# One attention stage as a single stream of steps: exponentials of 2048 and 1024 columns, contexts and denominators by column tiles

## What was changed

A block's 1024-column tile is now the unit of one stream over all blocks. Three score slots lie side by side in one PSUM tensor; a step takes two tiles (slots 0 and 1) or one (slot 2), and its exponential covers 2048 or 1024 columns; a ring of six Et tiles takes them. Contexts run three steps behind the scores, across block ends. The two heads' contexts go to the two halves of one PSUM tile's partitions, by matmuls of 64 columns at column positions 0 and 64 of the array, and the same is done with a matrix of ones, which gives the denominators already spread over 64 partitions. VectorE takes their reciprocal and multiplies. V holds 128 columns for each pair of heads and key group, without the column of ones. Q is loaded by blocks into three buffers, and the weight chunks have two buffers in place of one. VectorE takes up rounding one block later and rounds what is left after the last block.

```diff
-        V_sb = mk(st_V, "V_sb", [128, NTT * VBLK], BF16, side="right")
+        V_sb = mk(st_V, "V_sb", [128, NP * NTT * 128], BF16, side="right")
...
-        Qp = [mk(st2, f"Qp{i}", [128, TQ], BF16) for i in range(2)]
-        Et = [mk(st2, f"Et{i}", [128, 1024], BF16) for i in range(4)]
-        rlA = mk(st2, "rlA", [1, 512], BF16)
-        rlB = mk(st2, "rlB", [1, 512], BF16)
-        rl_ln = mk(st2, "rl_ln", [1, 512])
-        rlbc = mk(st2, "rlbc", [64, 512])
-        wst_ = mk(st2, "wst_", [128, 1024])
-        wst = [wst_, wst_]
-
-        ps2_S = [mkp(st2, f"ps2_S{i}", [128, 1024]) for i in range(2)]
-        ps2_cA = mkp(st2, "ps2_cA", [VW, 512])
-        ps2_cB = mkp(st2, "ps2_cB", [VW, 512])
-        ps2_rl = mkp(st2, "ps2_rl", [64, 512])
-        ps2_m = mkp(st2, "ps2_m", [128, 8])
+        Qb = [mk(st2, f"Qb{i}", [128, 512], BF16) for i in range(3)]
+        ER = 6
+        Et = mk(st2, "Et", [128, ER * 1024], BF16)
+        rec = mk(st2, "rec", [128, 512])
+        wst = [mk(st2, f"wst{i}", [128, 1024]) for i in range(2)]
+        ones64 = mk(st2, "ones64", [128, 64], BF16)
+
+        ps2_S = mkp(st2, "ps2_S", [128, 3072])
+        ps2_c = mkp(st2, "ps2_c", [128, 512])
+        ps2_d = mkp(st2, "ps2_d", [128, 512])
...
+        PIT = NTBQ * NTT
+
+
+
+        STEPS = []
+        STEP_OF = []
+        while len(STEP_OF) < NIT:
+            it = len(STEP_OF)
+            n = 2 if it % 3 == 0 and (it + 1) % PIT else 1
+            STEP_OF += [len(STEPS)] * n
+            STEPS.append((it, n))
+        LAST_STEP = {b: STEP_OF[b * NTT + NTT - 1] for b in range(NBLK)}
...
+            for blk in range(NBLK):
+                m, qh = blk // NTBQ, blk % NTBQ
+                if qh == 0:
+                    if m >= 2:
+                        e.wait_ge(SM["pSC"], STEP_OF[(m - 1) * PIT - 1] + 1)
+                    e.dma_start(out=Kp[m % 2][:], in_=kscr[m]
+                                ).then_inc(SM[f"dK{m % 2}"], 16)
+                if blk >= 3:
+                    e.wait_ge(SM["pSC"], LAST_STEP[blk - 3] + 1)
+                e.dma_start(out=Qb[blk % 3][:],
+                            in_=qscr[m, :, qh * 512:(qh + 1) * 512]
+                            ).then_inc(SM[f"dQ{blk % 3}"], 16)
...
+
+            def scores(s):
+                first, n = STEPS[s]
+                if first + n > 3:
+                    e.wait_ge(SM["aEX"], STEP_OF[first + n - 4] + 1)
+                last = None
+                for it in range(first, first + n):
+                    blk, j = it // NTT, it % NTT
+                    m = blk // NTBQ
+                    if j == 0:
+                        if blk % NTBQ == 0:
+                            e.wait_ge(SM[f"dK{m % 2}"], 16 * (m // 2 + 1))
+                        e.wait_ge(SM[f"dQ{blk % 3}"], 16 * (blk // 3 + 1))
+                    for h in range(2):
+                        rows = slice(64 * h, 64 * h + 64)
+                        o = (it % 3) * 1024 + h * 512
+                        last = e.matmul(
+                            ps2_S[:, o:o + 512],
+                            Kp[m % 2][rows, j * 128:(j + 1) * 128],
+                            Qb[blk % 3][rows, :],
+                            start=True, stop=True, tile_position=(64 * h, 0),
+                            skip_group_check=True)
+                last.then_inc(SM["pSC"], 1)
+
+            def weight_totals():
+                e.wait_ge(SM["vW1"], 64)
+                e.matmul(ps2_c[:, 0:2], ones_ff[:], wsum[:],
+                         start=True, stop=True,
+                         skip_group_check=True).then_inc(SM["pMS"], 1)
+                e.wait_ge(SM["vMS"], 4)
+
+            def context(s):
+                first, n = STEPS[s]
+                e.wait_ge(SM["aEX"], s + 1)
+                for it in range(first, first + n):
+                    blk, j = it // NTT, it % NTT
+                    m = blk // NTBQ
+                    if j == 0 and blk >= 1:
+                        e.wait_ge(SM["vEV"], blk)
+                        if blk == 17:
+                            weight_totals()
+                    o = (it % ER) * 1024
+                    v = (m * NTT + j) * 128
+                    for h in range(2):
+                        e.matmul(ps2_c[64 * h:64 * h + 64, :],
+                                 V_sb[:, v + 64 * h:v + 64 * h + 64],
+                                 Et[:, o + 512 * h:o + 512 * h + 512],
+                                 start=(j == 0), stop=(j == NTT - 1),
+                                 tile_position=(0, 64 * h),
                                  skip_group_check=True)
...
+                    last = None
+                    for h in range(2):
+                        last = e.matmul(ps2_d[64 * h:64 * h + 64, :],
+                                        ones64[:],
+                                        Et[:, o + 512 * h:o + 512 * h + 512],
+                                        start=(j == 0), stop=(j == NTT - 1),
+                                        tile_position=(0, 64 * h),
+                                        skip_group_check=True)
+                    last.then_inc(SM["pAV"], 1)
+
+            for s in range(len(STEPS)):
+                scores(s)
+                if s >= 3:
+                    context(s - 3)
+            for s in range(len(STEPS) - 3, len(STEPS)):
+                context(s)
 
         @block.scalar
         def _(e):
             e.wait_ge(SM["vMS"], 3)
...
+            for s, (it, n) in enumerate(STEPS):
+                m = it // PIT
+                e.wait_ge(SM["pSC"], s + 1)
+                if it + n > ER:
+                    e.wait_ge(SM["pAV"], it + n - ER)
+                e.activation(
+                    Et[:, (it % ER) * 1024:(it % ER + n) * 1024],
+                    ps2_S[:, (it % 3) * 1024:(it % 3 + n) * 1024],
+                    AF.Exp, bias=negG[:, m:m + 1],
+                    scale=1.0).then_inc(SM["aEX"], 1)
...
+                if blk == 17:
                     e.wait_ge(SM["pMS"], 2)
...
+                    e.tensor_scalar(wabs[:], ps2_c[:, 0:2], 1.0 / (D * FF),
                                     1e-5, ALU.mult, ALU.max)
...
+                    e.drain().then_inc(SM["vMS"], 1)
                     e.reciprocal(winv[:], wabs[:])
                     e.tensor_scalar(a1c[:], wabs[:, 0:1], 1.0 / 127.0, None,
                                     ALU.mult)
                     e.tensor_scalar(a2c[:], wabs[:, 1:2], 1.0 / 127.0, None,
                                     ALU.mult)
                     e.drain()
...
+                e.wait_ge(SM["pAV"], NTT * (blk + 1))
+                e.reciprocal(rec[:], ps2_d[:])
+                e.drain()
                 e.tensor_tensor(
...
+                    ctx_fm[:, m * TQ + qh * 512:m * TQ + (qh + 1) * 512],
+                    ps2_c[:], rec[:], ALU.mult)
                 e.drain().then_inc(SM["vEV"], 1)
                 for _ in range(4):
                     if blk < 16 and n_sum < 64:
                         sum_chunk(n_sum)
                         n_sum += 1
...
+                    elif blk >= 17 and n_round < 64:
                         round_chunk(n_round)
                         n_round += 1
+            while n_round < 64:
+                round_chunk(n_round)
+                n_round += 1
```

More of the change, by code:

```diff
@@ L428, in _ @@
             e.memset(qmax[:], 0.0)
-            e.memset(
-                V_sb.ap().rearrange("p (j2 h w) -> p j2 h w", h=16, w=VW)
-                [:, :, :, 64:65], 1.0)
             e.drain()
@@ L438, in _ @@
                         vv = V_sb.ap().rearrange(
-                            "p (j2 h w) -> p j2 h w", h=16, w=VW)
+                            "p (m j w) -> p j m w", m=NP, w=128)
                         e.tensor_scalar(
-                            vv[:, j, :, 0:64],
+                            vv[:, j, :, :],
                             ps1_v[j % 2].ap().rearrange(
-                                "p (h w) -> p h w", w=64),
+                                "p (m w) -> p m w", w=128),
                             r_tm[:, j:j + 1], None, ALU.mult)
@@ L517, in build_nc @@
         winv = mk(st_all, "winv", [128, 2])
-        for _n in ["dWs0", "dWs1"]:
+        for _n in ["dWs0", "dWs1", "dK0", "dK1", "dQ0", "dQ1", "dQ2",
+                   "vON"]:
             SM[_n] = st_all.enter_context(nc.semaphore(_n))
@@ L524, in build_nc @@
         Kp = [mk(st2, f"Kp{i}", [128, S], BF16) for i in range(2)]
-        Qp = [mk(st2, f"Qp{i}", [128, TQ], BF16) for i in range(2)]
-        Et = [mk(st2, f"Et{i}", [128, 1024], BF16) for i in range(4)]
-        rlA = mk(st2, "rlA", [1, 512], BF16)
-        rlB = mk(st2, "rlB", [1, 512], BF16)
-        rl_ln = mk(st2, "rl_ln", [1, 512])
-        rlbc = mk(st2, "rlbc", [64, 512])
-        wst_ = mk(st2, "wst_", [128, 1024])
-        wst = [wst_, wst_]
-        ps2_S = [mkp(st2, f"ps2_S{i}", [128, 1024]) for i in range(2)]
-        ps2_cA = mkp(st2, "ps2_cA", [VW, 512])
```

(83 more changed lines are left out.)

## The program it belongs to

```python
x = x + attn(layernorm(x), Wq, Wk, Wv, Wo)
x = x + bitlinear_ffn(layernorm(x), w1, b1, w2, b2)   # 1024 -> 4096 -> 1024, gelu

# attn
q, k, v = (t.reshape(B, S, 16, 64) for t in (x @ Wq.T, x @ Wk.T, x @ Wv.T))
q, k = rope(q), rope(k)
scores = jnp.einsum('bhqd,bhkd->bhqk', q, k) / math.sqrt(64)
ctx = jnp.einsum('bhqk,bhkd->bhqd', jax.nn.softmax(scores, axis=-1), v)
return ctx.reshape(B, S, D) @ Wo.T
```

## Where the time went without the edit

| what | value |
| --- | --- |
| time, median of 3 runs | 2423.14 us (2421.04 to 2425.22) |
| profiled execution: its time; its span on the slowest core, core 4 | 2417.42 us; 2415.9 us |
| spans of the 8 cores | 2402.1 to 2415.9 us |
| core 4, 1000 to 1200 us: TensorE busy, ScalarE busy, VectorE busy | 168.29, 181.04, 41.49 us |
| the same stretch: mean granted TensorE clock | 0.90 |
| core 4, 1800 to 1860 us (between attention and the output projection): TensorE busy, ScalarE busy | 5.38, 0.00 us |

### Profiler output for the unedited kernel

How to read it: one execution, slowest core, us unless ns; L and a number is a source line. 1 busy time by engine, 2 the same in 40 slices (tenths; PEclk the granted TensorE clock), 3 DMA queues, 4 the chain that set the end, 5 groups by cost and what they waited for, 6 DMA issues and landing times.

```text
span 2415.9 us, 28831 instructions; the slowest of 8 cores (2402.1 to 2415.9 us)
## 1 busy us (share of the span) xinstructions
PE 2016.9 (83%) x8229; PEld 678.9 (28%) x8274; DVE 942.0 (39%) x1545; ACT 1569.0 (65%) x1933; POOL 206.5 (9%) x336
## 2 busy tenths in 40 slices
PE   4769999988888888888888888888862599999998
PEld 1223333332222222222222222222210244444443
DVE  2324444551122222212132322222232777777773
ACT  3401111128989889898989898898960466666664
POOL 3311011100000000000000000000000100000000
PEclk8679999998989889898989888898986799999999
DMA  9923233331121122211212112121214122223222
GB/s 169 129 35 69 48 59 69 78 81 61 53 80 51 62 70 70 70 62 51 80 53 79 53 53 88 44 69 43 65 52 140 31 71 66 66 75 79 70 62 62
DMA packets 152105, 167.10 MB, mean 69 GB/s; under 512 B 91920, under 2 KB 124816, under 8 KB 150544
## 3 DMA queue, kind: packets, MB, share of 16 engines
q0 software_dynamic: 46016, 96.49, 17.1%
q1 hardware_dynamic: 105936, 68.77, 9.6%
HBM read 152.63 MB, written 20.97 MB: 72 GB/s over the span
## 4 chain that ended last, share of the span: by engine, by line
ACT 34%; PE 33%; DVE 13%; issue 11%; DMA 5%; DVEq 2%; ACTq 1%; POOL 0%; SPq 0%; POOLq 0%
ACT Et L684 29%; PE ps_k L400 6%; PE ps_f L919 6%; PE ps_v L375 5%; PE ps_cA L619 3%; PE ps_S L654 3%; DVE hq L1067 3%; DMA xb<-x_fm 2%; PE ps_cB L625 2%; DVE hm L1037 1%; ACT h_sc L1150 1%; PE ps_f L934 1%; PE ps_k L407 1%; DMA wo_b<-woT 1%; PE ps_n L416 1%
## 5 line engine op out<-in xcount | busy, mean ns | idle before, releaser
L684 ACT ACTIVATE Et<-ps_S,negG 128x1024 bf16<-128x1024 f32 x1024 | 1047.6, 1173 | 86.4 <-PE ps_S L659 79.4
L654 PE MATMUL ps_S<-Qp,Kp 64*128 64x512 bf16 x1024 | 412.0, 407 | 119.8 <-ACT Et L684 72.0
L619 PE MATMUL ps_cA<-Et,V_sb 128*65 128x512 bf16 x1024 | 436.1, 426 | 43.9 <-DVEq L765 37.3
L659 PE MATMUL ps_S<-Qp,Kp 64*128 64x512 bf16 x1024 | 423.4, 419 | 0.0
L625 PE MATMUL ps_cB<-Et,V_sb 128*65 128x512 bf16 x1024 | 414.2, 404 | 0.0
L919 PE MATMUL ps_f<-w1q,q1fm 128*128 128x512 fp8e4 x1024 | 232.3, 386 | 41.4 <-ACTq L1141 28.9
L654 PEld LDWEIGHTS ps_S<-Qp,Kp 64*128 64x128 bf16 x1024 | 93.7, 94 | 595.3 <-issue 595.2
L488 ACT ACTIVATE ksq<-krot 128x512 bf16<-128x512 bf16 x96 | 60.5, 630 | 294.3 <-DVEq L456 294.3
L934 PE MATMUL ps_f<-w2q,q2fm 128*128 128x512 fp8e4 x1024 | 223.6, 379 | 3.1 <-DMA q2fm<-hq 3.1
L619 PEld LDWEIGHTS ps_cA<-Et,V_sb 128*65 128x65 bf16 x1024 | 113.2, 111 | 302.5 <-issue 295.9
L753 DVE COPY rlbc<-ps_rl 64x512 f32<-64x512 f32 x32 | 21.8, 683 | 408.9 <-PE ps_rl L636 408.9
(11 more groups left out here) (157 smaller groups left out, 1885.0 us busy)
## 6 DMA issues: line engine op xcount, KB each, us to landing
wst_<-w1T POOLq DMA_DIRECT2D x64, 512.0 KB, 4.1
wst_<-w2T POOLq DMA_DIRECT2D x64, 512.0 KB, 3.7
xb<-x_fm POOLq DMA_DIRECT2D x64, 128.0 KB, 9.8
xr<-x_fm POOLq DMA_DIRECT2D x64, 128.0 KB, 4.7
kscr<-krot SPq DMA_DIRECT2D x64, 128.0 KB, 1.9
Kp<-kscr SPq DMA_DIRECT2D x8, 1024.0 KB, 4.7
y<-x_tmq SPq DMA_DIRECT2D x16, 512.0 KB, 3.5
y<-y SPq DMA_DIRECT2D x16, 512.0 KB, 2.7
```

The source lines that it names most:

```text
L619: e.matmul(ps2_cA[:], V_sb[:, jj * VBLK + (2 * m) * VW: jj * VBLK + (2 * m) * VW + VW], Et[itp % 4][:, 0:512], start=(jj == 0), stop=(jj = ...
L654: e.matmul(ps2_S[it % 2][:, 0:512], Kp[m % 2][0:64, j * 128:(j + 1) * 128], Qp[m % 2][0:64, qh * 512:(qh + 1) * 512], start=True, stop=Tru ...
L659: e.matmul(ps2_S[it % 2][:, 512:1024], Kp[m % 2][64:128, j * 128:(j + 1) * 128], Qp[m % 2][64:128, qh * 512:(qh + 1) * 512], start=True, s ...
L684: e.activation(Et[it % 4][:], ps2_S[it % 2][:], AF.Exp, bias=negG[:, m:m + 1], scale=1.0).then_inc(SM["aEX"], 1)
```

## Measured

Change in run time: -3.9%.

The changed kernel takes 2328.64 us (2327.11 to 2329.1, 4 runs) against 2422.77 us, a ratio of 0.961 (95% interval 0.9593 to 0.9626): 94 us less, half of the 188 us that the forecast number stood for. In some executions the cores of a die run at a lower clock and take longer; all times here leave those executions out.

A forecast was written before the change was run, and what follows sets the result against it. It took ScalarE's exponentials to bound attention, except behind block ends, where TensorE does. It summed 190 + 33 - 32 to about 190 us less, gave back 0 to 100 us for the clock, and predicted 2235 us, 2170 to 2340 us.

The forecast's parts named there:

- the forecast number: Whole kernel: predicted 2235 us, about 190 us less before giving back for the clock; 0.86 for faster.
- ScalarE sets the pace: Attention stage: ScalarE's exponentials bound it at 0.96 to 0.99 us a tile, except behind each block's end, where TensorE does.
- column tiles overlap: TensorE in attention: paired contexts and denominators overlap as row tiles do, so a tile needs about 0.82 us.
- the way to the other side: Attention on TensorE: column tiles don't overlap, 1.32 us a tile, kernel about 2545 us; chance of slower 0.12.
- the wide exponential: ScalarE in attention: one fixed part of three exponentials goes, 0.05 to 0.15 us, saving 17 to 50 us over 1024 tiles.
- what a block's end still costs: Block ends: reciprocal and product take about 1.5 us, mostly covered; 1 us added per block, 32 us.
- waiting score steps: Block ends: two score steps run ahead and cover most of the about 1.5 us of reciprocal and product.
- 190 us removed: Block ends: some 6 us per block go there before the change, which removes most of 32 x 6 = 190 us.
- a clock that still falls: Behind some block ends: TensorE's clock still falls, giving back 0 to 100 us of the gain.

## Review

### Why the prediction was right in its direction and took twice the gain

**The main cause of the outcome.** The change took 94 us off, and more than that, 133 us, stayed behind in one wait. At each block's end VectorE takes a reciprocal of 128x512 denominators out of PSUM, which lasts 3.36 us, and then a product of 0.69 us. Only then may TensorE write the next block's first context, since contexts and denominators have one PSUM tile each. TensorE stands still for 4.4 us, and ScalarE, which sets the stage's pace, pauses about 5 us (152.7 us over 30 block ends). With two copies to SBUF of 0.7 us each in front, and TensorE released behind them, the kernel took 2195.9 us in place of 2328.6 us; with the reciprocal taken twice it took 2444.8 us.

**Right: ScalarE sets the pace, and column tiles overlap.** The forecast put a tile at 0.82 us on TensorE, below ScalarE's 0.96 to 0.99 us. Three tiles take 2.87 us, 0.957 us each, with TensorE waiting 0.41 us for ScalarE before a wide step; its own work is 2.46 us, 0.82 us a tile, as forecast. A pair of context matmuls on the two column halves takes 0.41 us together at full clock, and the pair of denominators starts 0.24 us behind it. So the way to the other side, that the halves run one after another, did not come. The Trainium skill ("TensorEngine Tiling (Array Packing)", Theoretical Speedup) gives up to two times for a dimension of at most 64; the trace agrees, with 434 us busy for 2048 context matmuls of 419 ns, the two of a pair together.

**Right in size as a pace: the wide exponential.** The forecast gave 17 to 50 us; the paces, 0.997 against 0.957 us a tile, make it 41 us. In the time it is worth less: with all steps of one tile the kernel took 2350.9 us, 22 us more. A block's end costs 4.8 us with narrow steps and 5.3 us with wide ones, and that gives some 16 of the 41 us back. At one end ScalarE paused 3.25 and 0.42 us with narrow steps, and 4.90 and 1.30 us before wide ones; that it starts again sooner because a narrow step needs only one pair of scores was not shown by itself.

**The step that failed: what a block's end still costs.** The forecast put the reciprocal and the product at about 1.5 us, had waiting score steps cover most of it, and added 1 us a block, 32 us in all, against 190 us removed. No row had a reciprocal of this size; 1.5 us is about two passes at the 0.69 us of the product. The reciprocal measured 3.36 us alone, five times that. Nor did the waiting score steps cover most of it: ScalarE had 1.59 us of work in the 4 us of an eviction. From eviction to eviction, 31 blocks took 39.0 us each before and 35.9 us after; beyond the undisturbed pace a block's end cost 7.1 us before and 5.3 us after. So nearly 1.9 us a block went, 57 us in all, where 190 - 32 = 158 us were expected. These 57 us and the pace's 40 us over 31 blocks are the 97 us by which the 31 blocks became shorter.

**Allowed for, but not in the number: the clock.** The forecast gave back 0 to 100 us for a clock that still falls, and its number, 2235 us, took almost nothing of it. The clock is at 1.00 before a block's end and 0.54 in the 7 us after the stop. With matmuls of zero weights in the wait, and the eviction no shorter, the clock stayed at 1.00 and the kernel took 2284.4 us: the clock costs about 44 us or somewhat more, and a block's end costs 3.9 us in place of 5.3 us. It comes from the same wait; with TensorE released behind the two copies the clock was 0.99 over the stage without help, against 0.93.

**What is left.** With TensorE released behind the two copies 31 blocks took 31.6 us each (the last product starts 979.9 us after the first), 1.0 us above the pace of 30.6 us. That leaves at most some 31 us for any other cause at the block ends. How the 133 us of this release divide between wait and clock is known only from the one run that held the clock up, and there the added matmuls made some evictions longer. Whether TensorE could do more of the next scores ahead of the held context, which would cover more of the wait, was not tried. Behind attention the change left a stretch as it was: TensorE waits for the output projection's weights, 57.8 us before and 64.0 us after, since their load (27 and 31 us) starts only when VectorE has rounded its last weights.

### What to carry to other kernels

When work moves from one engine to another to free the first, price the operation on its new engine by a row of that operation, not by a row of the same shape, and ask what waits for it. Where an accumulator has a single buffer, copy it out and release it before any slow arithmetic on it. Price a stop with the clock that follows it: here a stop of 4.4 us cost 5.3 us a block end, and 3.9 us with the clock held up.

### What the runs showed of the hardware that was not expected

- A reciprocal of 128x512 float32 on VectorE takes 3358 ns out of PSUM and 3353 ns out of SBUF, where a product or a copy of the same shape takes 0.68 to 0.69 us; the operation is slow, not the memory. The Trainium skill ("VectorE: DVE Perf Modes", First, the fixed hardware budget) says that it is an iterative division with a repeat count of 8; no run here shows the mechanism, and the measured factor is 4.9.
- The exponential of 2048 columns takes 1967 ns against 1107 ns for 1024, but in the stream the saving is 0.12 us in three tiles (2.99 against 2.87 us), since successive exponentials already overlap.
- With 28 matmuls of a zero matrix of weights (3.2 us) in each wait of about 4.4 us the granted clock was 1.00 from 600 to 1640 us; without them it was 0.93 from 600 to 1700 us.
